# Four residual stages with paged attention: quad gathers one at a time, w2 in longer rows, and a new order of PE work

### What does this kernel compute?

```python
# x: (32, 32, 256)
x = x + einsum('bct,bcd->bdt', x, W0[itok_B_0_7])          # mixes tokens, weights by sequence
# paged attention: 8 heads in 4 groups, head width 32, window 128
q, k, v = x @ Wq.T, x @ Wk.T, x @ Wv.T
q, k = rope(rms(q), pos), rope(rms(k), pos)                # pos = kv_lens + token
k_blocks[blk, :, off] = k; v_blocks[blk, :, off] = v       # new tokens go into the pages
scores = q . k_all * SCALE, masked to pos - 128 < kpos <= pos
x = x + softmax(scores) @ v_all @ Wo.T
x = x + einsum('bct,bcd->bdt', x, W2[itok_B_1_198])        # mixes tokens again
x = x + x @ W.T + scaling * (x @ A[itok_B_0_6].T) @ Bm[itok_B_0_6].T
```

### What was edited?

- GpSimd gathers the quads of tiles 0 and 1 ahead of the overlays. Those of tile i + 1, from tile 2 on, are gathered right behind the overlay of tile i.
- The scratch copy of the w2 matrices in HBM is laid out as it will be read: two stores (one for each half of the sequences) write it in 128-byte pieces, and four loads in place of eight read rows of 2 KB.
- On PE, the second half of the query transposes moves from step 1 to step 2, `keys(n + 1)` moves behind `x2_out` and `y_done`, the first half of the query transposes no longer waits for the last `x2a`, and matmuls on a constant tile (`keep_busy`) are added in four places. `NX`, the number of tiles whose second mixing is done before the loop, goes from 6 to 5.
- DVE takes part of the rope of the keys and of the queries earlier, and the adapter's mask and identity before the loop. ACT's evacuations in step 0 follow the new order.

```diff
-NX = 6
+NX = 5
...
-    w2_b = nc.dram_tensor("w2_b", (B, T * T), F32, kind="Internal").ap()
+    w2_b = nc.dram_tensor("w2_b", (HPG, T, NT * 2, T), F32, kind="Internal").ap()
...
             sp.wait_ge(S["w2i"], 1)
-            sp.dma_start(w2_b, w2r[:, :]).then_inc(S["w2s"], 16)
+            for h in range(HPG):
+                sp.dma_start(w2_b[h].rearrange("c m d -> m c d"),
+                             w2r[16 * h:16 * h + 16, :].rearrange("m (c d) -> m c d", c=T)).then_inc(S["w2s"], 16)
...
-            sp.wait_ge(S["w2s"], 16)
-            w2_of = w2_b.rearrange("(m h k) (c d) -> h k c m d", h=2, k=2, c=T)
+            sp.wait_ge(S["w2s"], 16 * HPG)
             for b in range(BPT):
-                for k in range(2):
-                    sp.dma_start(w2d[32 * b:32 * b + 32, :, :].rearrange("p (m k) d -> p k m d", k=2)[:, k, :, :],
-                                 w2_of[b // HPG, k]).then_inc(S["w2dl"], 16)
+                sp.dma_start(w2d[32 * b:32 * b + 32, :, :], w2_b[b // HPG]).then_inc(S["w2dl"], 16)
...
-            for i in range(1, HT):
-                load_quads(i)
+            load_quads(1)
             pool.wait_ge(S["oi"], 1)
             pool.wait_ge(S["kvs"], 80)
             for i in range(NT):
                 overlay(i)
-                if 1 <= i < HT:
-                    load_quads(i + 3)
-                if i == HT - 1:
-                    load_quads(NT - 1)
+                if 1 <= i < NT - 1:
+                    load_quads(i + 1)
...
             rope(0, (1, 2, 3, 0))
+            rope(1, (1, 2))
             dve.wait_ge(S["lk"], 1)
...
-            rope(1, (0, 1, 2, 3, 4))
+            rope(1, (3, 0, 4))
...
-                if i == 5:
+                if i == NT - 1:
                     pe.wait_ge(S["lw"], 2)
...
             pe.wait_ge(S["rot"], 3)
+            for c in range(2):
+                q_transposes(2 * c, c)
+            for i in range(NX, NX + 2):
+                x0_rows(i)
             pe.wait_ge(S["x2e"], NX)
-            for c in range(2):
-                q_transposes(2 * c, 4 + c)
+            keep_busy(5, 8)
...
                 if n == 0:
-                    pe.wait_ge(S["qte"], HT)
-                    for i in range(NX, NT):
-                        x0_rows(i)
-                    for i in range(NX, NT):
+                    for i in range(NX, NX + 2):
                         x0_mixed(i)
+                    x0_rows(NT - 1)
+                    x0_mixed(NT - 1)
+                    keep_busy(Y_BANK, 8)
+                if n == 1:
+                    keep_busy(Y_BANK, 4)
+                if n == 2:
+                    pe.wait_ge(S["rot"], 4)
+                    for c in range(2):
+                        q_transposes(HT + 2 * c, X_BANK - c)
                 if 1 <= n <= NT:
                     for g in range(G):
                         pv(n - 1, g)
                 if n == 1:
-                    pe.wait_ge(S["rot"], 4)
-                    for c in range(2):
-                        q_transposes(HT + 2 * c, X_BANK - c)
-                if n + 1 < NT:
-                    keys(n + 1)
+                    keep_busy(Y_BANK, 6)
                 if 0 <= n - 2 < NT:
                     x2_out(n - 2)
                 if 0 <= n - 3:
                     y_done(n - 3)
+                if n + 1 < NT:
+                    keys(n + 1)
```

More of the change, by code:

```diff
@@ L360, in w2bd_out @@
                 if b == 0:
-                    act.wait_ge(S["w2dl"], 128)
+                    act.wait_ge(S["w2dl"], 16 * BPT)
                     act.wait_ge(S["msd"], 2)
@@ L387, in _ @@
                 act.wait_ge(S["qtp"], 2 * c + 2)
-                acopy(qT[:, 2 * c:2 * c + 2, :, :].rearrange("p i h t -> p (i h t)"), ps[4 + c][:, 0:512])\
+                acopy(qT[:, 2 * c:2 * c + 2, :, :].rearrange("p i h t -> p (i h t)"), ps[c][:, 0:512])\
                     .then_inc(S["qte"], 2)
@@ L415, in _ @@
             kt_out(0)
+            for i in range(NX, NX + 2):
+                x0_out(i)
             for n in range(NT + 4):
@@ L423, in _ @@
                         om_evacuated(n - 2)
-                    if n == 0 and h >= 4 and h - 4 < NT - NX:
-                        x0_out(NX + h - 4)
-                if n == 0:
-                    for i in range(NX, NT):
-                        x2a_out(i)
+                    if n == 0 and h == 1:
+                        x0_out(NT - 1)
+                    if n == 0 and h >= 3 and h % 2 == 1:
+                        x2a_out(NX + h // 2 - 1)
                 if n + 1 < NT:
@@ L619, in _ @@
             rope(2)
+            rope(3, (0,))
             def masks(tiles):
@@ L637, in _ @@
             masks(slice(0, 2))
-            rope(3, (0,))
+            v.tensor_scalar(m3[:, :], I("adapt"), C("aid"), fd[:, 64:65], ALU.is_equal, ALU.mult)
+            dve.wait_ge(S["w3"], 16)
+            for c in range(2):
+                v.tensor_tensor(w3_sb[:, c, c * P:(c + 1) * P], w3_sb[:, c, c * P:(c + 1) * P], ident, ALU.add)\
+                    .then_inc(S["w3i"], 1)
             def minima(n):
@@ L694, in _ @@
                     transposes(n, 0)
+                if n == 2:
+                    for c in range(2):
+                        dve.wait_ge(S["qtp"], HT + 2 * c + 2)
+                        v.tensor_copy(qT[:, HT + 2 * c:HT + 2 * c + 2, :, :].rearrange("p i h t -> p (i h t)"),
+                                      ps[X_BANK - c][:, 0:512]).then_inc(S["qte"], 2)
+                if n < NT:
                     transposes(n, 1)
@@ L702, in _ @@
                     normalised(n - 1)
-                if n == 1:
-                    for c in range(2):
[L705 to L709, removed]
-                    for c in range(2):
-                        v.tensor_tensor(w3_sb[:, c, c * P:(c + 1) * P], w3_sb[:, c, c * P:(c + 1) * P], ident, ALU.add)\
-                            .then_inc(S["w3i"], 1)
                 if 0 <= n - 2 < NT:
@@ L836, in keys @@
                     pe.wait_ge(S["smn"], H * n)
+                else:
+                    pe.wait_ge(S["qte"], HT)
                 for j in range(NCH):
@@ L1010 @@
                            np.repeat(np.arange(P, dtype=np.int32)[:, None], NT, axis=1),
-                           col(a["itok_B_1_198"][p % B]), row(a["itok_B_0_6"].astype(np.int32))], axis=1)
+                           col(a["itok_B_1_198"][BPT * (p % 16 // 2) + 2 * (p // 16 % 2) + p % 2]), row(a["itok_B_0_6"].astype(np.int32))], axis=1)
     kvc = np.ones((NPHYS, BLOCK, ROW), np.float32)
```

### Where does the old version spend its time?

How to read it: one execution, slowest core, us unless ns; L and a number is a source line. 1 busy time by engine, 2 the same in 40 slices (tenths; PEclk the granted TensorE clock), 3 DMA queues, 4 the chain that set the end, 5 groups by cost and what they waited for, 6 DMA issues and landing times.

```text
span 137.0 us, 5682 instructions
## 1 busy us (share of the span) xinstructions
PE 116.3 (85%) x2462; PEld 99.2 (72%) x2462; DVE 85.9 (63%) x321; ACT 61.7 (45%) x160; POOL 62.7 (46%) x65
## 2 busy tenths in 40 slices
PE   6937999999674477985789999999999989996982
PEld 6826998886563446874569887889798868976861
DVE  3699997989995099997573264384765638501220
ACT  3053555548886487930271253382645538110121
POOL 5477777100287788777787787786000000000000
PEclk9999999999999755555555557999999999997799
DMA  4966137999101125133172111130301001010102
GB/s 111 373 157 256 43 99 239 298 240 280 37 7 24 45 54 147 35 87 131 49 242 93 47 24 49 20 92 16 82 5 43 7 5 38 5 43 5 38 0 77
DMA packets 11176, 12.47 MB, mean 91 GB/s; under 512 B 4472, under 2 KB 8962, under 8 KB 11152
## 3 DMA queue, kind: packets, MB, share of 16 engines
q0 software_dynamic: 3456, 6.74, 17.2%
q1 hardware_dynamic: 7408, 4.82, 12.0%
q10 hardware_dynamic: 288, 0.56, 1.3%
HBM read 13.38 MB, written 2.38 MB: 115 GB/s over the span
## 4 chain that ended last, share of the span: by engine, by line
PE 50%; DVE 11%; DMA 11%; POOL 10%; issue 9%; SPq 5%; ACT 2%; POOLq 0%
PE pp L871 15%; PE pp L895 8%; PE pp L853 8%; POOL w0bd L255 6%; PE pp L913 6%; PE pp L882 4%; SPq L236 3%; DMA kv_tok<-kvn 3%; PE pp L905 3%; DVE sm L647 3%; DMA w_b<-w2r 3%; PE pp L840 3%; PE pp L919 3%; DMA ii<-ints 2%; DVE PT L657 2%
## 5 line engine op out<-in xcount | busy, mean ns | idle before, releaser
L255 POOL DMA_INDIRECT kvw<-kv_tok,oidx x40 | 40.8, 1019 | 24.1 <-DMA kv_tok<-kvn 12.2
L871 PEld LDWEIGHTS pp<-kvw,PT 32*64 32x64 f32 x1280 | 24.0, 156 | 5.1 <-issue 4.4
L871 PE MATMUL pp<-kvw,PT 32*64 32x33 f32 x1280 | 25.0, 238 | 1.9 <-issue 1.3
L401 ACT ACTIVATE pr<-sm,mn 128x160 f32<-128x160 f32 x64 | 22.1, 417 | 9.9 <-DVE mn L647 9.9
L647 DVE CUSTOM_DVE_ANT_0 sm<-pp,mask 128x160 f32<-128x160 f32 x64 | 16.3, 321 | 10.8 <-PE pp L853 10.8
L739 PE MATMUL pp<-wqkv_sb,x0T 128*128 128x128 f32 (+1 forms) x96 | 16.9, 318 | 0.2
L853 PE MATMUL pp<-KT,qT 32*32 32x160 f32 x512 | 14.1, 383 | 2.4 <-ACT KT L296 2.4
L739 PEld LDWEIGHTS pp<-wqkv_sb,x0T 128*128 128x128 f32 x96 | 13.9, 191 | 2.4 <-ACT q L296 0.8
L657 DVE STREAM_TRANSPOSE PT<-pr 128x640 f32<-128x640 f32 x16 | 13.3, 838 | 3.5 <-ACT pr L401 3.5
L296 ACT ACTIVATE KT<-pp 128x640 f32<-128x640 f32 x8 | 5.6, 703 | 20.5 <-PE pp L840 20.5
L853 PEld LDWEIGHTS pp<-KT,qT 32*32 32x32 f32 x512 | 9.8, 123 | 5.1 <-ACT KT L296 2.8
(11 more groups left out here) (159 smaller groups left out, 181.1 us busy)
## 6 DMA issues: line engine op xcount, KB each, us to landing
xs<-x SPq DMA_DIRECT2D x2, 512.0 KB, 5.8
out<-sq SPq DMA_DIRECT2D x8, 128.0 KB, 1.7
kvw<-kv_tok,oidx POOLq DMA_INDIRECT x40, 2.7
kv_tok<-kvn SPq DMA_DIRECT2D x2, 264.0 KB, 3.6
wqkv_sb<-wqkv ACTq DMA_DIRECT2D x1, 512.0 KB, 3.8
kv_tok<-kvn SPq DMA_DIRECT2D x2, 256.0 KB, 4.3
w_sb<-w SPq DMA_DIRECT2D x1, 384.0 KB, 3.6
cst<-consts SPq DMA_DIRECT2D x1, 286.5 KB, 4.3
```

The lines of the kernel that those rows point to most:

```text
L255: pool.indirect_dma_start(out=dst, out_offset=None, in_=src, in_offset=bass.IndirectOffsetOnAxis(ap=idx, axis=0), **kw).then_inc(s, 16)
L401: nc.scalar.activation(pr[:, h // HPG, :, h % HPG, :], sm[:, h, :].rearrange("p (c s) -> p c s", s=T), ACT.Exp, bias=mn[:, n % 2, h:h + 1] ...
L871: last = mm(ps[O_BANK + b % 2][half:half + 64, E_ * g:E_ * g + E_], PT[rows, n % 2, g, c, :], kvw[rows, n, c, at:at + E_], start=(c == 0), ...
```

### How long did it take before?

| | |
|---|---|
| median of three runs | 138.62 us (137.05 to 139.7) |
| the profiled execution: own time | 138.91 us |
| its span | 137.0 us |
| PE busy | 116.3 us (85%) |
| DVE, ACT, POOL busy | 85.9, 61.7, 62.7 us |

### Did it help?

The kernel now needs 8.3% more time.

| | before | after |
|---|---|---|
| median | 138.92 us (137.05 to 139.7, 4 runs) | 149.77 us (148.18 to 150.99, 4 runs) |
| span of the profiled execution | 137.0 us | 148.1 us |
| PE busy | 116.3 us (85%) | 123.3 us (83%) |
| POOL busy | 62.7 us | 62.5 us |

The change made the kernel slower. The ratio is 1.083, with a 95% interval of 1.061 to 1.105.

What follows compares the result with a forecast made beforehand. PE bound the kernel before; GpSimd would become the limit, quads 11.8 us apart (6.6 + 5.2). Last keys at 118 to 121 us, span end 144 to 147, plus 1.6: 147 us predicted, range 140 to 154.

Steps and rivals of the forecast that it cites:

- GpSimd becomes the limit: Gathers from tile 2 on: each quad's whole landing stands on GpSimd's own line, each quad 11.8 us behind the one before.
- The terms of that step: Per tile on GpSimd: 6.6 us for five overlay gathers plus 5.2 us landing, perhaps half a microsecond less without a neighbour.
- The start: Before the loop: four w2 loads in place of eight, some 0.65 us each, one more store; first overlay 35.3, not 36.77.
- The last keys and the end: Last tile on PE: keys at 118 to 121 us, against 109.5; then 27.5 us less 1.5 us, span end 144 to 147.
- The strongest way to a faster kernel: Quads land in 3.4 us, overlays start 3 us sooner, last keys at 108, time 136 us; faster by over 2%: 0.05.
- A side step that failed: On PE: savings from extra matmuls, new order and clock are hidden by the wait; no size given.

### Why was the prediction right, and where it was off?

The kernel became slower, 149.77 us against 138.92, because GpSimd issues each quad gather from the third tile on directly ahead of the overlay that needs it, and then stands still until it has landed: 27.2 us in six waits, with all six landings on the chain that ends last. That is the main cause, and it was shown from both sides. The new gather order alone, put into the kernel before, took 150.75 us. The whole change with each quad gathered one overlay earlier took 140.37 us, with 0.3 us of such waits left. Not all of the 27.2 us are lost: in the kernel before, GpSimd's last overlay had landed at about 97 us, some 12 us ahead of PE's use of it. PE now takes the last keys 13.8 us later, and the rest behind them is 2.7 us shorter, so that the span grew by 11.1 us.

- **GpSimd becomes the limit.** The prediction said that the landing of every quad would stand on GpSimd's own line. It does. On average each quad goes out 12.06 us behind the one before (48.84 to 109.16 us in five steps), where 11.8 us were predicted.
- **The terms of that step.** The landing was put at 5.2 us, the median of the kernel before, or half a microsecond less, and it took 4.2 to 5.5 us on the chain, with a median of 4.6 us from issue. But one term had been left out: from the landing to the first overlay GpSimd needs another 0.8 us (the last quad landed at 114.38 us and the overlay began at 115.14). The two together are 5.0 to 6.3 us, so that the step came out near 11.8 us because the left-out restart and the shorter landing nearly cancel. The Trainium skill, page "DMA: Bandwidth & Descriptors", section "Anatomy of one DMA — SWDGE (gpsimd) path", gives a fit of 2.0 us and the bytes at 436 GB/s; for the 532 KB of a quad that would be an estimate of 3.2 us. The trace does not agree: no quad of this loop landed in under 4.2 us, and the measurement decides.
- **The start.** The first overlay was put at 35.3 us and came at 35.79; it was 36.77 before. Four w2 loads in place of eight saved 3.2 us of issue on SyncE, as was reckoned in kind, but the store in 128-byte pieces landed up to 5.4 us behind its issue, where the store in whole rows took 3.83 us. This later landing was not in the sum, nor was DVE, whose rotation of the keys ended 2.0 us later than before and released the store that the first overlay waits for. The right start is thus partly luck.
- **The last keys and the end.** PE was to take the last tile's keys at 118 to 121 us, and took them at 123.35. Against 121 us that is 1.2 us for the later quad, 0.8 us for its landing and the restart, and 0.3 us for the last overlay's landing. From there to the end the prediction had 26 us, the 27.5 us of the kernel before less 1.5 us for Wo and the adapter, and it took 24.8 us. That it was less was not foreseen: the 27.5 us held two halts of PE, 0.47 and 1.32 us, that did not come here, while 0.8 us of waiting for the evacuated keys came in new. The two errors cancel in part, so that the span ended at 148.1 us where 144 to 147 were predicted. The time was put at 1.6 us above the span, where the profiled execution of the kernel before has 138.91 against 137.0 us, which is 1.9.
- **The strongest way to a faster kernel.** For 136 us the prediction named quads that land in 3.4 us and overlays that start 3 us earlier. Neither came: the shortest landing read in the loop of any run was 4.1 us, and the overlays started 1.0 us earlier.
- **A side step that failed.** The prediction said that PE's savings from the new order, the added matmuls and the clock were hidden by the wait. The clock did rise, but with the waits gone no saving of time is to be seen: the changed kernel took 140.37 us (each quad one overlay earlier), or 142.59 us (the old gather order put back), and the kernel before 138.54 us; before these runs 131 us had been expected of both. Without the added matmuls as well it took 136.77 us (132.26 to 140.27), which is not clear of the kernel before either.

Why the rest gives nothing can be followed in the traces, though it was not tested by a run of its own. One step of the loop at full clock takes 9.2 us with the keys behind Wo and each quad one overlay earlier, where it took 7.6 us in the kernel before. This is the chain of that kernel, and then that of the kernel before, from scores (L857, L853) to scores:

```profile
103.64 1.31 PE pp L857 x64
...
106.91 2.09 PE pp L874 x130
109.00 0.41 issue
109.41 0.66 PE pp L874 x27
110.07 1.09 PE pp L898 x8
...
112.09 0.71 ACT KT L292
...
112.84 1.31 PE pp L857 x64
```

```profile
96.17 1.24 PE pp L853 x63
...
99.37 2.46 PE pp L871 x160
...
103.79 1.30 PE pp L853 x61
```

Of the 1.6 us more, 0.8 us are PE's wait while ACT evacuates the keys, which Wo (L898, L895) and the last adapter matmul covered before, and 0.7 us are a longer multiplication by the values (L874), which halts in its middle for 0.4 us.

With the keys put back ahead of Wo the first part went (waits of 2.4 us in place of 6.5), and the time stayed at 140.16 us. In the profile of that kernel the halts take the gain. Three steps in a row hold one, of 0.7 to 0.9 us, and behind each the granted clock was 0.62 to 0.65 for 3.4 to 3.9 us, where it had been 0.92 to 1.00 ahead of it. Wo's eight matmuls, which take 1.09 us at full clock, took 1.9 to 2.0 us there. This is one of the three, 10.1 us from scores (at 92.21 us) to scores:

```profile
95.79 2.22 PE pp L874 x142
98.01 0.70 issue
...
99.62 1.87 PE pp L898 x8
...
102.34 1.66 PE pp L857 x64
```

With the keys behind Wo and without the added matmuls there was one halt, in the last tile, and three steps at full clock took 8.5 to 8.7 us; that kernel in turn ran from 45 to 88 us at a clock of 0.55 to 0.65. So each variant gains in one place and loses in another. These profiles are of one execution each, the runs of such a kernel differ by 6 to 8 us, and whether the halts bring the clock down was not tested. This open end does not touch the main cause.

### What carries over to other kernels?

A transfer that is waited for on the queue that issues it adds its whole landing time to that queue, once for each tile, unless other work of the queue stands in between: here 27.2 us in six tiles. One overlay of 6.5 us in between was enough to cover 4 to 5.5 us, and gathering further ahead showed no further gain (142.59 against 140.37 us). When such a queue has slack (GpSimd was done some 12 us ahead of PE's last keys), the first of that time is free. So compare the step that the queue will have with the step of the engine that sets the pace, 12 against 7.6 us here, before moving its work.

### What did the runs show of the hardware that was not expected?

- TensorE's granted clock could be held up without a gain. With 26 matmuls on a constant tile the stretch from 45 to 66 us had a granted clock of 1.00 (2.4 GHz), and without them 0.55, close to its lower level of 1.2 GHz; the time was 140.37 us with them and 136.77 us without, with ranges that overlap.
- PE halts for 0.2 to 1.9 us in the middle of a row of 160 matmuls, and no semaphore ends the halt. With the old gather order put back it came behind the 154th, 142nd, 130th and 119th matmul in four successive tiles, and the other kernels with the added matmuls halted at the same places of the same tiles where they did. The traces point to the loading of PE's instructions: from 44 us on the profiles of the seven kernels show 20 halts (five of them in the rows of the keys or of Wo, up to 2.0 us), and each ended 1.2 to 1.6 us behind the end of a 16 KB packet on the instruction queue. No run varied this, so that the cause is inferred.
- A quad's gather, issued by GpSimd, is shown in the changed kernel's loop as 0.95 us of work, and its data land 4.2 to 5.5 us behind its start. The Trainium skill, page "Perfetto Trace Analysis", section "Per-instruction lifecycle: what the profiler-reported window actually captures", says that for such a DMA the profiled end is that of writing the descriptors and not of the transfer. The trace agrees: the wait behind the 0.95 us was up to 5.4 us.
